# Recurrent layer with a gated feed-forward block: the transposes of five steps move from TensorE to the DMA engines

**Profile.** How to read it: one execution, slowest core, us unless ns; L and a number is a source line. 1 busy time by engine, 2 the same in 40 slices (tenths; PEclk the granted TensorE clock), 3 DMA queues, 4 the chain that set the end, 5 groups by cost and what they waited for, 6 DMA issues and landing times.

```text
span 2703.5 us, 34648 instructions; the slowest of 8 cores (2695.8 to 2703.5 us)
## 1 busy us (share of the span) xinstructions
PE 2667.3 (99%) x12480; PEld 1213.8 (45%) x12480; DVE 1902.7 (70%) x2684; ACT 718.5 (27%) x938; POOL 60.0 (2%) x118
## 2 busy tenths in 40 slices
PE   6999999999999999999999999999999999999999
PEld 3444444444444444444444444444444444444444
DVE  7969487594883948849397593966939579394873
ACT  4223222232231322313123131331313213132220
POOL 1000000000000000000000000000000000000000
PEclk9999999999999999999999999999999999999999
DMA  9999999899996996456554554646556554565542
GB/s 171 184 182 193 196 185 197 181 203 208 209 227 169 254 265 208 179 160 216 169 203 167 178 201 155 218 172 187 187 171 207 174 183 184 156 225 172 181 155 94
DMA packets 120743, 508.73 MB, mean 188 GB/s; under 512 B 51072, under 2 KB 51072, under 8 KB 68480
## 3 DMA queue, kind: packets, MB, share of 16 engines
q1 hardware_dynamic: 104304, 391.15, 42.7%
q0 software_dynamic: 16128, 115.35, 25.8%
q10 hardware_dynamic: 144, 0.03, 0.0%
HBM read 551.58 MB, written 58.72 MB: 226 GB/s over the span
## 4 chain that ended last, share of the span: by engine, by line
PE 92%; DMA 4%; DVE 3%; issue 1%; ACT 0%; DVEq 0%; POOLq 0%; ACTq 0%
PE PS L350 31%; PE PS L337 31%; PE PS L322 16%; PE PS L365 13%; DMA ring<-w 4%; DVE pq L672 1%; DVE pq L675 1%; DVE xt L677 1%; DVE pq L659 0%; DVE gg L664 0%; PE PS L287 0%; DVE pq L656 0%; DMA par_s<-par 0%; PE PS L301 0%; DVE st L522 0%
## 5 line engine op out<-in xcount | busy, mean ns | idle before, releaser
L337 PE MATMUL PS<-xT,ring 128*128 128x512 bf16 x4096 | 894.5, 379 | 0.0
L350 PE MATMUL PS<-ring,h 128*128 128x512 bf16 x4096 | 887.2, 379 | 1.7 <-DMA ring<-w 1.7
L350 PEld LDWEIGHTS PS<-ring,h 128*128 128x128 bf16 x4096 | 400.6, 98 | 485.7 <-issue 3.5
L337 PEld LDWEIGHTS PS<-xT,ring 128*128 128x128 bf16 x4096 | 400.9, 98 | 483.1
L438 ACT ACTIVATE h<-PS,par_s 128x512 bf16<-128x512 f32 x512 | 352.1, 688 | 501.0 <-PE PS L337 501.0
L322 PE MATMUL PS<-xT,ring 128*128 128x512 bf16 x2032 | 449.0, 379 | 0.0
L672 DVE TENSOR_TENSOR pq<-pq,PS 128x512 f32<-128x512 f32 x128 | 88.1, 688 | 483.6 <-PE PS L365 464.4
L631 DVE TENSOR_TENSOR_SCAN yy<-ab,carry,pq 128x512 f32<-128x512 f32 x256 | 314.1, 1269 | 0.0
L322 PEld LDWEIGHTS PS<-xT,ring 128*128 128x128 bf16 x2032 | 198.9, 98 | 239.7
L445 ACT ACTIVATE gg<-gg 128x512 f32<-128x512 f32 x128 | 77.9, 627 | 728.3 <-DVE gg L664 728.1
L433 ACT ACTIVATE xn<-PS,ab 128x1024 bf16<-128x1024 f32 x128 | 142.6, 1114 | 411.4 <-PE PS L322 407.6
(11 more groups left out here) (73 smaller groups left out, 940.4 us busy)
## 6 DMA issues: line engine op xcount, KB each, us to landing
ring<-wb SPq DMA_DIRECT2D x275, 1024.0 KB, 6.1
ring<-w POOLq DMA_DIRECT2D x108, 1024.0 KB, 20.0
xt<-x SPq DMA_DIRECT2D x64, 512.0 KB, 7.2
out<-xt SPq DMA_DIRECT2D x60, 512.0 KB, 10.4
wb<-ring SPq DMA_DIRECT2D x24, 1024.0 KB, 14.9
out<-xt SPq DMA_DIRECT2D x8, 256.0 KB, 2.0
ring<-w POOLq DMA_DIRECT2D x2, 512.0 KB, 8.8
xT<-xn SPq DMA_TRANSPOSE x40, 5.7
```

What stands on the lines that cost most here:

```text
L337: inst = eng.matmul(bk(4 + mi % 4), w[:, o:o + 128], xT[:, kc * N:(kc + 1) * N], start=(kc == 0), stop=(kc == CH - 1))
L350: inst = eng.matmul(bk(i - q + tb), h1[:, o:o + 128], w[:, kl * 512:(kl + 1) * 512], start=(q == 0 and kl == 0), stop=(q == 3 and kl == 7) ...
```

**Timings so far.**

| what | value |
|---|---|
| time, median (lowest) | 2703.05 us (2703.02) |
| profiled execution, its own time | 2704.62 us |
| its span, slowest core | 2703.5 us |
| TensorE / VectorE / ScalarE / GpSimd busy | 99% / 70% / 27% / 2% |
| DMA queue of the casts (q0), share of 16 engines | 25.8% of the span |
| DMA queue of SyncE (q1), share | 42.7% of the span |
| TensorE's waits for weights, whole run | 5.3 us (Cx) and 1.7 us (W2) |
| landing of an x load, a cast, a DMA transpose, median of the run | 7.2, 20.0, 5.7 us |
| normalization for step 3: on ScalarE | 484.37 us, for 4.63 us |
| first matmul of step 3 (Bu) | 536.9 us |

**Computes.**

```
xn  = layernorm(x)                                   # x: [8, 8192, 1024] float32
Bu  = (B_re + 1j*B_im) * exp(gamma_log) @ xn         # 1024 complex states per token
xs  = scan over tokens: xs[t] = Lambda * xs[t-1] + Bu[t]
s   = Re(C @ xs) + D * xn
h   = relu(xn @ W1 + b1)                             # 4096 wide
g   = silu(h @ W2 + b2)
out = x + s * g
```

**Modification.** The constant that names the first step whose tokens are transposed by DMA goes from 6 to 1. TensorE's transposes and ScalarE's evictions remain for step 0 alone; the DMA transposes, issued at the place in SyncE's order where they were, now start in step 0 for step 1. The waits that depend on the constant move with it.

```diff
-BY_DMA = LAST_KEEP + 1
+BY_DMA = 1
```

**Forecast.** TensorE, busy for 99% of the span, was taken to bound the kernel: 2703 - 11.5 us of transposes gives 2691.5, plus 36 us of waits (12 in three steps) about 2728 us, range 2691 to 2795.

**Effect.** The edit cost 3.2% of the run time.

The changed kernel takes 2794.05 us (median; 2780.23 to 2801.05), beside 2703.05 us (2703.02 to 2711.73) for the kernel before. The ratio of the means is 1.0319, with a 95% interval of 1.0259 to 1.0379: slower by over 2%. In some executions, whatever the kernel, the cores of one die show a lower granted clock and the time is up to a fifth longer; all times, medians and ratios in this document are of the other executions. The profiled execution took 2799.52 us; its slowest core has a span of 2798.4 us, the others lie between 2752.8 and 2790.7 us.

A forecast was written before the change was run, and what follows sets the result against it.

The forecast's parts named there:

- the likeliest case: Half the drain bound, 12 us of wait in each of three steps: about 2728 us, within 2%, chance 0.61.
- the rival: Transposes fully interleaved with casts: 2691.5 + 85 = 2776 us, the strongest way to slower by over 2%, chance 0.38.
- the dearest case that was added up: Full interleaving of transposes with casts at the early step boundaries: 2691.5 + 85 = 2776 us.
- TensorE bounds the kernel: TensorE is busy for 99% of the span; transposing matmuls removed at five step boundaries save 2.3 us each, 11.5 us.
- The forecast floor: Time with only TensorE's transposes taken away at five boundaries: 2703 - 11.5 = 2691.5 us.
- The hardware queue loses to the casts: In early steps, one 0.7 us cast packet ahead of every small packet makes four transposes need 190 us, against 48.
- The drain of the casts in flight: One cast's landing, 26.8 us, bounds the xT wait: up to 25 us in each of the first three steps, 5 in the last two.
- the halving: Half the drain bound taken as likeliest at the early boundaries: 12 us in three steps, adding 36 us.
- Stores of kept weights behind the transposes: SyncE issues these stores behind the transposes, which delays casts that wait for them; no separate size given.

**Why the prediction missed the likeliest case and held the rival.**

The forecast was 2728 us, within 2% of before; measured were 2794 us, 3.2% slower. **The main cause: in the early steps the DMA transposes run into weight casts that already fill the 16 DMA engines; both slow down, the transposed tokens (xT) come late, and TensorE stands still for 75.3 us on the slowest core of the profiled execution, 62.3 us of them at one step boundary.** With the casts held back while the transposes run, the wait for xT was gone on all cores and the time 2715.5 us; with the casts replaced by plain loads of half the bytes from step 1 on it was 2693.9 us. Which of the two, the conversion or the bytes, makes a cast hold the engines so long is open. The stated range, 2691 to 2795 us, held the result by 1 us, and that is luck: no term of the sum leads to its upper end, since the dearest case that was added up gave 2776 us.

- *TensorE bounds the kernel, and taking its transposes away saves 2.3 us per step, 11.5 us in all.* Right. With casts in step 0 alone, a later step with DMA transposes took 165.8 us and one with TensorE's 168.1 us. The forecast floor of 2691.5 us was nearly reached, at 2693.9 us, once no casts were left from step 1 on.
- *The hardware queue loses to the casts: one cast packet passes for every small packet.* Right while casts fill the engines: from 330 to 350 us both queues moved 464 packets each. The Trainium skill's page "DMA: Bandwidth & Descriptors" says, under "Queues, rings and completion order", that each DMA engine goes round its queues packet by packet; the trace agrees, 464 to 464. A transpose of 256 KB in small packets then gets a small packet's share of the bytes, 0.12 MB in 20 us beside 3.39 MB of casts. It is not the whole of it: while TensorE stood still, 529 cast packets passed beside 2958 of SyncE's queue, and the transposes crawled all the same.
- *The drain of the casts in flight, one cast's landing of 26.8 us, bounds the wait at 25 us per step, and half of that is the likeliest.* This step failed, twice. The bound was taken from a landing time in the kernel before, with no transposes beside the casts; with them two casts took 57.6 us to land, and the wait was 62.3 us at one boundary, 9.3 and 3.7 us at two others and nothing at the other two. And the halving had no row behind it: the profile already showed the engines 96% taken or more, and the same text had put the transposes of a step, 4 x 67 small packets per engine at one per 0.7 us cast packet, at 190 us, where 48 us were free.
- *Stores of kept weights behind the transposes delay casts.* A side effect. GpSimd's waits for such stores grew from 138.5 to 281.0 us, but with the order unchanged and the casts held back TensorE no longer waited for xT. Nor do they explain the one long wait for Cx weights, 20.4 us: by the kernel's order that cast was issued at 712.33 us, after a store that stood ahead of the transposes, and took some 44 us to land.
- *The rival, full interleaving, at 2776 us.* Nearer in mechanism, and too low by 18 us: its waits were bounded by the same drain, 25 us in each of three steps, and came as 62.3 us in one, 20.4 us for a Cx chunk plus 9.3 us in another and little in the rest.

The rows account for the loss: on the slowest cores the span grew by 94.9 us. Waits for xT give 75.3, for Cx weights 24.7 - 5.3 = 19.4, for W1 and W2 weights 4.4 - 1.7 = 2.7; Bu and Cx matmuls at a lower granted clock after the waits 454.7 - 449.0 = 5.7 and 488.0 - 485.2 = 2.8; the transposes taken away -11.5. That is 94.4 us. Which boundary suffers differs from core to core (spans of 2752.8 to 2798.4 us in one execution), and the slowest core sets the time.

**What to carry to other kernels.**

Work moved from a full engine to DMA paid here in the steps where the DMA engines had room (2.3 us per step) and cost far more than it saved where casts filled them. So read the share of each queue in the stage itself, and multiply the moved work's packets per engine by the length of the packets that will stand between them. When that product is longer than the slack (here 190 us against 48), expect a wait and do not halve it without a reason; the product does not give its size, since on the slowest core TensorE waited at three of five boundaries, for 3.7 to 62.3 us. And do not bound the wait by a landing time that was measured without the new traffic. If the traffic on the other queue can be held back for the time that the small packets need (here 14 to 47 us per step), most of the loss comes back (here 2794.05 to 2715.5 us), but moving nothing in the crowded steps was at least as good (2707.4 us in the same comparison).

**What the runs showed of the hardware.**

- **A few casts left are enough to stall a transpose.** With the casts held back, a stretch of 18 us had only 43 cast packets, 1.3 engines' worth, and yet all transposes together moved 779 packets and kept their queue "busy" for 135% of 16 engines; with no casts, 3145 packets went in 4 us. Spread over 16 engines, 779 packets are 49 per engine, nearly the number of the cast packets. That fits a transpose whose packets on all engines wait for the one or two engines that still have casts, but the trace does not name the engine of a packet, so this is not shown. The Trainium skill's page "DMA: Bandwidth & Descriptors" notes, under "Latency and other measured facts", that engines 7 and 15 are usually slower than the others in traces, and gives as a best guess, not certain, a cause that belongs to transfers issued by GpSimd; no run here shows it.
- **A long wait costs a little more than itself.** While TensorE stood still from 369.0 to 430.8 us its granted clock was 0.53 of full speed on average, so nearly all the time the lower of its two levels (1.2 GHz of 2.4); it was 0.61 from 430.8 to 435 us and 1.00 after that, and the first 32 Bu matmuls took 8.65 us where 32 take 7.07 us at the full clock.

```profile
369.00:430.80 61.80, 0.00 (x0) 0.00 (x0) 3.36 (x5) 0.00 (x0) 1.05 (x2) 0.53 1.27 82
```

(The line gives the stretch, its length, the busy time of TensorE, its weight loads, VectorE, ScalarE and GpSimd, then the granted clock, the DMA share and GB/s.)
